# Turning the rows of a spectral layer on two engines: square blocks on VectorE, pairs of banks on TensorE

## The edit

In layers 1 to 3 VectorE turns rows 0 to 31 (the first 8 of the 16 turns) itself, out of `a` and into `chan`, in 24 instructions of 32 lanes x 16 rows x 32 pixels; lanes 0 to 31 of `chan` hold the constant matrix, which stays. 17 of the 24 are issued behind the inverse columns of the layer ahead, each waiting until its four (or eight) groups of rows are in `a`; one follows each of VectorE's four copies of the row spectra, and three follow the column spectra. TensorE turns the other 8: turn 8 ahead of the row spectra, 10 behind them, 9 ahead of the column spectra, 11 and 12 as a pair in the middle of the mixing, 13 and 14 ahead of the last modes and 15 behind them. Layer 0 keeps its 16 turns on TensorE, but in the new order: five pairs, one after every 48 matmuls of the mixing. The rest of the diff fits the semaphore counts.

```diff
--- before.py
+++ after.py
@@ -1249,9 +1249,20 @@
     NZ, NF = H // 4, CH // 5
     Y2 = KY // 2
 
-    TURNS, LAST = NZ, (NZ - 2, NZ - 1)
-    BETWEEN = [t for t in range(NZ) if t not in (0, 2) + LAST]
-    TURN_EVERY = MODES // len(BETWEEN)
+    OWN_TILES, OWN_GROUP = 8, 4
+    BLOCKS = [(g, q, r) for g in range(OWN_TILES // OWN_GROUP) for r in range(1, 4) for q in range(4)]
+    first_turn = lambda layer: OWN_TILES if layer else 0
+    def emptied(layer, t):
+        return (NZ + (layer - 1) * (NZ - OWN_TILES) + t - OWN_TILES if layer else t) // 2
+    emptied_all = lambda layer: emptied(layer, NZ)
+    def turns_at(layer):
+        pairs = [(t, t + 1) for t in range(first_turn(layer) + 3, NZ - 3, 2)]
+        every = MODES // (len(pairs) + 1)
+        return {every * (i + 1): pair for i, pair in enumerate(pairs)}
 
     KYS, THIRDS = 4, KY // 4
     GSB, RO, PAIRS = G * S2 * B2, 2 * WID, WID // 2
@@ -1264,6 +1275,7 @@
     with Phase(nc, "spec") as ph:
 
         xin, wsm, wz, unit, fw, fh, ih, iw = ahead.xin, ahead.wsm, ahead.wz, ahead.unit, ahead.fw, ahead.fh, ahead.ih, ahead.iw
+        own_turned = ph.sem("own_turned")
         own_group, part_sign, normed = ahead.own_group, ahead.part_sign, ahead.normed
         layers = ExitStack()
         of_layers = lambda name, shape: layers.enter_context(nc.sbuf_tensor(f"spec_{name}", shape, F32))
@@ -1324,7 +1336,7 @@
 
         low, high = slice(0, 64), slice(64, ML)
 
-        turns_of = lambda y: [t for i, t in enumerate(BETWEEN) if ((i + 1) * TURN_EVERY - 1) // (NX * KYS) == y]
+        turns_of = lambda layer, y: [t for n, pair in turns_at(layer).items() if (n - 1) // (NX * KYS) == y for t in pair]
         fill = lambda layer: wide(wsm[:, layer, :], H, 1)
         def rows_of(t):
             return [16 * (t // 4) + t % 4 + 4 * m for m in range(4)]
@@ -1395,8 +1407,9 @@
 
                     sp.wait_ge(m_done, THIRDS * (layer - 1))
                     load_weights(layer)
-                sp.wait_ge(c_out_v, LAYERS * TURNS // 2)
-                sp.wait_ge(c_out_s, LAYERS * TURNS // 2)
+                sp.wait_ge(c_out_v, emptied_all(LAYERS - 1))
+                sp.wait_ge(c_out_s, emptied_all(LAYERS - 1))
+                sp.wait_ge(own_turned, (LAYERS - 1) * len(BLOCKS))
                 sp.dma_start(raw_mats[:, :, :].rearrange("p o a -> p (o a)"), sphere).then_inc(mats_in, 16)
 
                 sp.wait_ge(j_out_v, LAYERS * 5)
@@ -1478,6 +1491,7 @@
                 def column_spectra(layer):
                     pe.wait_ge(w_out_v, (layer + 1) * NF // 2)
                     pe.wait_ge(w_out_s, (layer + 1) * NF // 2)
+                    turn_rows(layer, first_turn(layer) + 1)
                     for t in range(Y2):
                         if t >= 2:
                             pe.wait_ge(x_out, layer * Y2 + t - 1)
@@ -1492,7 +1506,7 @@
 
                 def turn_rows(layer, t):
 
-                    n = (layer * TURNS + t) // 2
+                    n = emptied(layer, t)
                     if n:
                         pe.wait_ge(c_out_s if t % 2 else c_out_v, n)
                     bank = pa[:, 0, :] if t % 2 else pc[:, 0, :]
@@ -1514,13 +1528,14 @@
                                 n += 1
                                 if n % (NX * KYS) == 0:
                                     mm.then_inc(m_done, 1)
-                                if n % TURN_EVERY == 0:
-                                    turn_rows(layer, BETWEEN[n // TURN_EVERY - 1])
+                                for t in turns_at(layer).get(n, ()):
+                                    turn_rows(layer, t)
                         if y:
                             turn_modes(layer, y - 1)
-                    for t in LAST:
-                        turn_rows(layer, t)
+                    turn_rows(layer, NZ - 3)
+                    turn_rows(layer, NZ - 2)
                     turn_modes(layer, THIRDS - 1)
+                    turn_rows(layer, NZ - 1)
 
                 def turn_modes(layer, y):
 
@@ -1541,7 +1556,7 @@
                 def inverse_columns(layer):
                     pe.wait_ge(t_out_v, (layer + 1) * (TM - TM // 2))
                     pe.wait_ge(t_out_s, (layer + 1) * (TM // 2))
-                    pe.wait_ge(c_out_v, (layer + 1) * TURNS // 2)
+                    pe.wait_ge(c_out_v, emptied_all(layer))
                     for t in range(5):
                         if t >= 3:
                             pe.wait_ge(j_out_v, layer * 5 + t - 2)
@@ -1553,8 +1568,10 @@
                         mm.then_inc(j_done, 1)
 
                 def rows_out(layer):
-                    pe.wait_ge(c_out_v, (layer + 1) * TURNS // 2)
-                    pe.wait_ge(c_out_s, (layer + 1) * TURNS // 2)
+                    pe.wait_ge(c_out_v, emptied_all(layer))
+                    pe.wait_ge(c_out_s, emptied_all(layer))
+                    if layer:
+                        pe.wait_ge(own_turned, layer * len(BLOCKS))
                     pe.wait_ge(j_out_v, (layer + 1) * 5)
                     pe.wait_ge(j_out_s, (layer + 1) * 5)
                     for t in range(NZ):
@@ -1605,17 +1622,18 @@
                 pe.wait_ge(iw_laid, 1)
                 pe.wait_ge(pm_blank, 1)
                 for layer in range(LAYERS):
-                    pe.wait_ge(a_out, layer * NZ + 1)
-                    turn_rows(layer, 0)
+                    pe.wait_ge(a_out, layer * NZ + first_turn(layer) + 1)
+                    turn_rows(layer, first_turn(layer))
                     row_spectra(layer)
-                    turn_rows(layer, 2)
+                    turn_rows(layer, first_turn(layer) + 2)
                     column_spectra(layer)
                     mix(layer)
                     inverse_columns(layer)
                     if layer < LAYERS - 1:
                         rows_out(layer)
-                pe.wait_ge(c_out_v, LAYERS * TURNS // 2)
-                pe.wait_ge(c_out_s, LAYERS * TURNS // 2)
+                pe.wait_ge(c_out_v, emptied_all(LAYERS - 1))
+                pe.wait_ge(c_out_s, emptied_all(LAYERS - 1))
+                pe.wait_ge(own_turned, (LAYERS - 1) * len(BLOCKS))
                 pe.wait_ge(j_out_v, LAYERS * 5)
                 pe.wait_ge(j_out_s, LAYERS * 5)
                 for n in range(NZ + 3):
@@ -1662,7 +1680,7 @@
                         nc.scalar.activation(o, z, ACT.Copy).then_inc(w_out_s, 1)
 
                 def rows_turned(layer, t):
-                    act.wait_ge(c_done_s, (layer * TURNS + t) // 2 + 1)
+                    act.wait_ge(c_done_s, emptied(layer, t) + 1)
                     nc.scalar.activation(chan[:, 4 * t:4 * t + 4, :].rearrange("p h f -> p (h f)"), pa[:, 0, :], ACT.Copy).then_inc(c_out_s, 1)
 
                 def mix_out(layer, t):
@@ -1691,16 +1709,18 @@
                     activate(n)
                 for layer in range(LAYERS):
                     spectra_out(layer)
+                    rows_turned(layer, first_turn(layer) + 1)
 
                     for y in range(THIRDS):
-                        for t in turns_of(y):
+                        for t in turns_of(layer, y):
                             if t % 2:
                                 rows_turned(layer, t)
                         mix_out(layer, y)
                         if y:
                             turned_out(layer, y - 1)
-                    rows_turned(layer, LAST[1])
+                    rows_turned(layer, NZ - 3)
                     turned_out(layer, THIRDS - 1)
+                    rows_turned(layer, NZ - 1)
                     columns_out(layer)
                     if layer < LAYERS - 1:
                         for t in range(NZ):
@@ -1746,7 +1766,7 @@
                     nc.vector.tensor_tensor(f1p[1][:, :], f1[:, :], f1p[0][:, :].bitcast(F32), ALU.subtract).then_inc(weights, 1)
 
                 def rows_turned(layer, t):
-                    dve.wait_ge(c_done_v, (layer * TURNS + t) // 2 + 1)
+                    dve.wait_ge(c_done_v, emptied(layer, t) + 1)
                     nc.vector.tensor_copy(chan[:, 4 * t:4 * t + 4, :].rearrange("p h f -> p (h f)"), pc[:, 0, :]).then_inc(c_out_v, 1)
 
                 def mix_out(layer, t):
@@ -1773,34 +1793,48 @@
                                 op = nc.vector.tensor_copy(o, z)
                             op.then_inc(t_out_v, 1)
 
+                def turn_own(layer, blocks):
+                    for g, q, r in blocks:
+                        dve.wait_ge(a_out, layer * NZ + OWN_GROUP * (g + 1))
+                        rows, lanes, pixels = slice(4 * OWN_GROUP * g, 4 * OWN_GROUP * (g + 1)), slice(32 * r, 32 * r + 32), slice(32 * q, 32 * q + 32)
+                        nc.vector.transpose(chan[lanes, rows, pixels], a[pixels, lanes, rows].rearrange("p c h -> p h c")).then_inc(own_turned, 1)
                 dve.wait_ge(groups_in, 32)
                 for layer in range(LAYERS):
-                    rows_turned(layer, 0)
+                    rows_turned(layer, first_turn(layer))
```

(12 more changed lines are left out.)

## What the kernel has to compute

```python
def _L2_conv_ref(x, ...):                     # G, WID, M1, M2 = 4, 10, 12, 12; H = W = 64
    h = _gconv1x1(concat(x, grid), fc0_w, fc0_b)
    for i in range(4):
        h1 = _spectral_conv(h, sp_w1[i], sp_w2[i])   # rfft2, 12x12 modes twice, mixing, irfft2
        h2 = _gconv1x1(h, w_w[i], w_b[i])
        h = h1 + h2
        if i < 3:
            h = _gswish(h, betas[i])
    h = _gswish(_gconv1x1(h, fc1_w, fc1_b), betas[3])
    return _gconv1x1(h, fc2_w, fc2_b)
```

## Where the time went without the edit

| | |
|---|---|
| measured time, median of 3 | 513.52 us |
| time of the profiled execution | 509.27 us |
| span of its slowest core | 507.4 us (cores 499.5 to 507.4) |
| mean granted TensorE clock of that core | 0.948 |
| TensorE matmul busy | 433.8 us (85%) |
| TensorE weight load busy | 380.5 us (75%) |
| VectorE busy | 279.3 us (55%) |
| ScalarE busy | 241.9 us (48%) |
| GpSimd busy | 74.2 us (15%) |

### Profiler output for the unedited kernel

How to read it: one execution, slowest core, us unless ns; L and a number is a source line. 1 busy time by engine, 2 the same in 40 slices (tenths; PEclk the granted TensorE clock), 3 DMA queues, 4 the chain that set the end, 5 groups by cost and what they waited for, 6 DMA issues and landing times.

```text
span 507.4 us, 12497 instructions; the slowest of 8 cores (499.5 to 507.4 us)
## 1 busy us (share of the span) xinstructions
PE 433.8 (85%) x5450; PEld 380.5 (75%) x5450; DVE 279.3 (55%) x622; ACT 241.9 (48%) x491; POOL 74.2 (15%) x42
## 2 busy tenths in 40 slices
PE   0498699989999599989998988999889998899676
PEld 0487588878979459868998878988789886765276
DVE  3787777778766424744037442275331654757470
ACT  2487978885451152244531445314363134577420
POOL 7000000003400027503030003300003000025100
PEclk9999999999989789995999979999899998999869
DMA  8238800206241695424000060000000000301140
GB/s 207 85 88 181 198 14 1 63 11 159 62 125 36 209 203 111 44 49 101 1 1 3 4 147 1 1 1 5 1 2 1 1 5 21 142 1 22 28 112 19
DMA packets 19561, 31.30 MB, mean 62 GB/s; under 512 B 4133, under 2 KB 17867, under 8 KB 18291
## 3 DMA queue, kind: packets, MB, share of 16 engines
q1 hardware_dynamic: 18474, 28.02, 23.0%
q0 software_dynamic: 352, 2.35, 1.4%
q10 hardware_dynamic: 681, 0.14, 0.2%
HBM read 24.65 MB, written 5.84 MB: 60 GB/s over the span
## 4 chain that ended last, share of the span: by engine, by line
PE 51%; ACT 7%; DVE 6%; issue 1%; ACTq 0%
PE spec_pa L1565 9%; PE spec_pa L1474 7%; PE spec_pa L1500 4%; PE spec_pb L1489 4%; PE spec_pc L1500 4%; PE spec_pm L1512 4%; PE spec_pa L1575 3%; ACT spec_cols L1688 3%; PE spec_pa L1464 3%; DVE spec_xm L1788 2%; PE spec_pb L1552 2%; PE spec_pb L1538 2%; PE spec_pm L813 2%; PE spec_pm L1598 2%; PE spec_pb L1589 1%
## 5 line engine op out<-in xcount | busy, mean ns | idle before, releaser
L1750 DVE COPY spec_chan<-spec_pc 128x512 f32<-128x512 f32 x32 | 22.2, 692 | 98.4 <-PE spec_pc L1500 98.4
L1666 ACT ACTIVATE spec_chan<-spec_pa 128x512 f32<-128x512 f32 x32 | 19.1, 598 | 83.2 <-PE spec_pa L1500 83.2
L674 PE MATMUL front_banks<-front_cml_moved,front_cml_near 128*128 128x128 f32 x240 | 41.1, 295 | 10.6 <-ACT front_cml_moved L519 10.6
L1565 PE MATMUL spec_pa<-spec_cols,spec_chan 128*128 128x96 f32 x384 | 43.5, 275 | 4.1 <-ACT spec_cols L1688 4.1
L1565 PEld LDWEIGHTS spec_pa<-spec_cols,spec_chan 128*128 128x128 f32 x384 | 43.1, 192 | 4.6 <-issue 4.6
L674 PEld LDWEIGHTS front_banks<-front_cml_moved,front_cml_near 128*128 128x128 f32 x240 | 32.6, 197 | 15.9 <-ACT front_cml_moved L519 15.7
L1656 ACT ACTIVATE spec_a<-spec_pa 128x320 f32<-128x320 f32 x64 | 28.0, 437 | 34.0 <-PE spec_pa L1565 23.3
L671 PE MATMUL front_banks<-front_cml_logis,front_cml_near 128*128 128x128 f32 x240 | 38.2, 284 | 5.3 <-DVE front_cml_logis L570 5.3
L671 PEld LDWEIGHTS front_banks<-front_cml_logis,front_cml_near 128*128 128x128 f32 x240 | 34.6, 200 | 7.3 <-issue 5.4
L1474 PE MATMUL spec_pa<-kept_fw,spec_a 128*128 128x96 f32 x320 | 37.3, 278 | 0.0
L1474 PEld LDWEIGHTS spec_pa<-kept_fw,spec_a 128*128 128x128 f32 x320 | 36.7, 191 | 0.6 <-ACT spec_a L1656 0.2
(11 more groups left out here) (258 smaller groups left out, 887.2 us busy)
## 6 DMA issues: line engine op xcount, KB each, us to landing
spec_wt<-table_mix_w SPq DMA_DIRECT2D x4, 1800.0 KB, 11.4
front_cml_win<-scratch_xnp SPq DMA_DIRECT2D x9, 245.6 KB
front_sph_w<-table_sph_w POOLq DMA_DIRECT2D x2, 1024.0 KB, 12.0
scratch_sphere<-front_gate_last_mats SPq DMA_DIRECT2D x1, 1976.0 KB, 6.8
spec_raw_mats<-scratch_sphere SPq DMA_DIRECT2D x1, 1976.0 KB, 7.7
front_cml_x<-x SPq DMA_DIRECT2D x2, 512.0 KB, 7.7
front_cml_near<-table_near SPq DMA_DIRECT2D x1, 1024.0 KB, 12.6
front_normed<-scratch_xnp SPq DMA_DIRECT2D x1, 618.8 KB, 5.9
```

Of the source, the lines that this page charges most:

```text
L674: mm = nc.tensor.matmul(cols(acc, c), mats(1, c), cols(moved, c), start=False, stop=c == PER - 1, skip_group_check=True)
L1565: mm = nc.tensor.matmul(pa[:, t % 2, m * WIDE:(m + 1) * WIDE], chan[:, h, :], cols[:, h * CS:h * CS + WIDE], start=m == 0, stop=True, skip ...
L1750: nc.vector.tensor_copy(chan[:, 4 * t:4 * t + 4, :].rearrange("p h f -> p (h f)"), pc[:, 0, :]).then_inc(c_out_v, 1)
```

## On the chip

The edit cost 2.3% of the run time.

The kernel after takes 525.53 us as the median of 4 runs (523.04 to 531.63), the kernel before 513.62 us (509.45 to 514.68). The ratio of after to before is 1.0232, 95% interval 1.0157 to 1.0307: 12 us slower, where 20 us faster was forecast.

What follows compares the result with a forecast made beforehand. The prediction took TensorE to bound the spectral layers. It summed 6.3 + 1.5 - 1.0 = 6.8 us a layer, 20.4 us saved in three layers, to 493 us, range 483 to 507.

Steps and rivals of the forecast that it cites:

- That TensorE bounds the layers where the turns stand: Spectral layers: TensorE sets the time, running the second layer's mixing from 275.7 to 300.0 us almost without a pause.
- The price of a block of 512 elements on VectorE: VectorE in layers 1 to 3: each of the 24 blocks a layer was taken to cost 0.65 to 0.75 us.
- the strongest way to a slower kernel: Blocks cost 1.4 us through a far stride, three layers lose some 7 us each, about 535 us; slower had chance 0.08.
- The charge for VectorE's work: Row spectra and mixing: 17 blocks ending 1 to 2 us late and three delaying mixed modes cost 1.0 us a layer.
- The gain of 6.3 us a layer: TensorE in layers 1 to 3: eight turns of 0.79 us leave it, all on the path, saving 6.3 us a layer.
- The 1.5 us a layer for fewer switches between turns and mixing: Mixing: fewer switches between turns and matmuls, and no wait of the modes for a turn's copy, save 1.5 us a layer.

## Review

### Why the prediction was wrong

The main cause of the measured outcome: VectorE's blocks. The kernel after takes 525.5 us; with the blocks alone taken away it takes 503.4 us, the ratio to the kernel before falling from 1.0232 to 0.9764. The largest part is seen in the row spectra of layers 1 to 3. On core 3 the time from their start to that of the column spectra grew from 10.4 us a layer to 21.1, 20.4 and 20.2 us, 30.5 us in all: 20.7 us are waits of TensorE for VectorE's first copy, 6.6 to 7.4 us in each layer, 7.7 us are slower matmuls, with the granted clock at 0.50 for some 4.6 us behind each wait, and some 2 us are the turn that now stands ahead of the column spectra. Against these 30.5 us the mixing brought 12.0 us in the three layers. With the same blocks spread over other places of VectorE's queue the kernel took 516.6 us (ratio 1.0107): the wait was gone on half of the cores, but others grew, so the place of the blocks is only a part of what they cost.

**That TensorE bounds the layers where the turns stand** was right of the kernel before: a turn held it for 0.79 us and waits were short.

**The price of a block of 512 elements on VectorE, 0.65 to 0.75 us, failed.** It was taken from a contiguous copy out of PSUM (0.69 us), although a copy with far strides took 1.03 us in the same trace. It measured 1.05 us. The forecast had named a block made dear by its far stride (1.4 us) as the strongest way to a slower kernel, which had a chance of 0.08, and that came, at 1.05 us. With a contiguous read the transpose takes 0.704 us, and a plain copy inside SBUF with the same far stride 0.594 us; the price comes from the two together. So that copy would have been no guide for a transpose at its stride, and why the other copy's 1.03 us came so near isn't shown.

**The charge for VectorE's work, 1 us a layer, failed most of all.** The forecast let the 17 blocks behind the inverse columns end 1 to 2 us past the end of rows out, too early to hold up TensorE much. They lasted 18.4 us; begun 4.3 us into rows out, they ended 8.2 us behind its 14.5 us, while TensorE can go on only through two banks. It waited 7.4 us in layer 1, of which the missed price makes some 6 us (an estimate, 17 x 0.35). Nothing could be taken back, as the wait falls into a stage in which TensorE is busy without a gap in the kernel before (9.3 us for its 80 matmuls, idle 0.0). The queue also held more than the forecast had counted: with the blocks of layer 1 made to read contiguously, at 0.70 us each, TensorE still waited 3.6 us there, as the copy of a turn and four short operations of the head's weights stand between the last block and the awaited copy, and one of them took 2.34 us instead of 0.23 beside a copy of GpSimd. The other two layers don't have these operations; with plain copies of 0.594 us in place of the blocks TensorE waited 0.8 us in one of them. So at the price taken the charge might have held in those two, which no run shows. The three blocks behind the column spectra, for which the charge was meant too, took 3.16 us in layer 1, and no wait of TensorE for VectorE follows them in the first third of the mixing beyond 0.2 us.

**The effect on the clock was not in the sum.** The 60 matmuls behind the wait took 9.5 us; at the pace of the kernel before (80 in 9.3 us) they take 7.0, so each wait cost some 2.5 us again. The Trainium skill, page "TensorE: Matmul & The Clock Gate", section "What's actually happening", describes a clock that is granted by how busy TensorE has been recently; the trace agrees, with 1.00 ahead of the wait of 7.4 us and 0.50 behind it.

**The gain of 6.3 us a layer, for eight turns of 0.79 us that were all to come off the path, failed too.** With the new order alone, all turns still on TensorE, the kernel took 509.5 us (ratio 0.9891), and with 24 turns fewer and no blocks 503.4 us (0.9764): 6.5 us of the 19 us that these turns had held TensorE. Much of their time went into waits marked "issue" between mixing matmuls: on core 3 these were 1.3 us over the span in the kernel before, 8.1 us with the new order alone and 14.0 us without the turns. TensorE had run out of instructions. The mixing of a layer is 576 matmuls and 576 weight loads of about 10 ns a pair, in the run without the blocks the transfers of instructions came 3.4 to 5.1 us apart, and a block of 128 pairs is used up in 1.3 us. In the kernel before most came 3.7 us apart in the same stage, and the turns between the mixing matmuls, long for their few instructions, filled that time. Leaving out half of the mixing matmuls took the waits from 14.0 to 0.2 us and the time from 503.4 to 470.9 us, 27 us by the ratios, where those matmuls' own busy time fell by 6.2 us on the slowest cores; the rest is the waits, and the clock, whose mean rose from about 0.91 to 0.96. On the same cores the matmuls that turn the mixed modes back, the same 120 in both runs, took 26.6 and 18.1 us. How much of the 27 us is the clock wasn't separated.

**The 1.5 us a layer for fewer switches between turns and mixing, and for the modes' wait for copies, which was to go,** came out at 1.4 us: the new order alone gave 1.1% (0.5 to 1.7%), 5.6 us over four layers. That the size fits is partly luck. The wait of the modes for copies didn't go (9.1 us before, 11.8 us with the new order, on core 3), and the waits marked issue in the mixing grew from 1.3 to 8.1 us, which other savings outweighed.

### What to carry to other kernels

Work moved to an engine that is 55% busy isn't free when it stands in that engine's queue ahead of a copy that the bounding engine waits for: lay the moved work's length against the time until that copy is due, and count what else stands there. Spreading it over the queue only moves the harm where other copies are awaited too: here that brought back about a quarter of it. Take the price of an operation from a row of that same operation with that stride, or give a wide range. And where a stage is made of very short instructions, longer ones among them may be hiding the supply of instructions: taking those away yields waits marked "issue" instead of time.

### What the runs showed of the hardware

- VectorE's transpose of 32 x 512 floats inside SBUF: 0.704 us with contiguous reading, 1.05 us with a stride of 256 bytes; a copy with that stride 0.594 us.
- Beside a 4.5 us copy of GpSimd, short operations of VectorE inside SBUF ended only with it: 1.71 and 2.34 us instead of 0.23 for a cast, 4.6 instead of 0.3 us for a subtraction. In the kernel after the transposes kept their 1.05 us beside the same copy. No run moved GpSimd's copy, so that it is the cause is read from these times only.
- TensorE's instructions arrived in blocks of 256 (0.017 MB), 3.4 to 5.1 us apart in the mixing; matmuls of some 10 ns a pair use such a block up in 1.3 us, and TensorE then waits 0.4 to 3.5 us, with no releaser shown. In the second layer of the run without blocks the granted clock was 0.67 from 279.0 to 287.5 us and 0.50 from there to 295.2 (1.00 in the same mixing of the kernel before).
